# Four layers on a residual stream: the last return, local attention and routing as one stage of two batch groups

## The diff under test

The restore stage, the four local-attention stages and the four single-route stages, and the helpers they used, are removed. One stage takes their place: two groups of two batches (eight tiles each) go through the same steps, and every engine issues the steps of both groups in one fixed order, sorted by slot numbers. All 32 row returns stand first in GpSimd's order; the first multiplication of a mix and both normalizations are applied on ScalarE. The sum of residual and bias that a mix is added to is made inside the second mixture, half a batch in each of eight blocks. The core of the diff, without the removed lines:

```diff
-def sparse_mixture_stage(nc, m, tag, tiles, blocks, place, tokens, table, results, w1, b1, w2, b2):
+def sparse_mixture_stage(nc, m, tag, tiles, blocks, place, tokens, table, results, w1, b1, w2, b2, aside=None):
...
         @block.vector
         def _(dve):
+            link = linker(dve, k["step"])
+
...
                 if i + 1 < blocks:
                     take_tokens(i + 1)
+                if aside is not None:
+                    aside(link, i)
                 for t in range(nt):
...
+def final_phase(nc, m, loc, w, results, tokens, table):
+    G, NB = 2, B // 2
+    NG2 = NB * NT
+    SHARED = 4
+    order = Order()
+    for g in range(G):
+        at, mixed = 30 * g, 20 * g
+        for t in range(NG2):
+            for c in range(2):
+                order.put(mixed + 2.5 * t + 1.25 * c, "return", g, 2 * t + c)
+            order.put(mixed + 2.5 * t + 4.5, "mix", g, t)
+        for h in range(2):
+            order.put(mixed + 2.5 * (4 * h + 3) + 4.7, "mstat", g, h)
+            order.put(at + 34 + 1.5 * h, "lstat", g, h)
+            order.put(at + 74 + 1.5 * h, "pstat", g, h)
+        order.put(at + 24.5, "mcentre", g)
+        order.put(at + 27.5, "mroot", g)
+        order.put(at + 30, "mlast", g)
+        order.put(at + 37, "lroot", g)
+        order.put(at + 77, "proot", g)
+        for i in range(NB):
+            order.put(at + 40 + 2.4 * i, "lapply", g, i)
+            order.put(at + 80 + 2.4 * i, "papply", g, i)
+            order.put(at + 80.1 + 2.4 * i, "pcopy", g, i)
+            for c in range(DC):
+                order.put(at + 42.5 + 2.4 * i + 0.6 * c, "lturn", g, DC * i + c)
+                order.put(at + 82.5 + 2.4 * i + 0.6 * c, "pturn", g, DC * i + c)
+        order.put(at + 46, "lscore", g)
+        for i in range(NG2 // 2):
+            order.put(at + 48 + i, "lc", g, i)
+            order.put(at + 67.5 + i, "lout", g, i)
+            order.put(at + 69.5 + i, "ladd", g, i)
+        order.put(at + 54, "lsoft", g)
+        order.put(at + 58, "lweigh", g)
+        for i in range(NB):
+            order.put(at + 64 + 0.5 * i, "lal", g, i)
+        order.put(at + 86, "plogit", g)
+        order.put(at + 89, "psoft", g)
+        order.put(at + 91, "pchoose", g)
+        order.put(at + 94, "prank", g)
+        order.put(at + 95, "pplace", g)
+        order.put(at + 98, "pscatter", g)
+    order.close()
+    STEPS, upto = order.steps, order.upto
+
...
+        @block.gpsimd
+        def _(pool):
+            for kind, g, n in STEPS:
+                if kind == "return":
+                    t, c = n // 2, n % 2
+                    nc.gpsimd.indirect_dma_start(
+                        out=k["pairs"][:, g, t, c, :], out_offset=None, in_=results[:, :],
+                        in_offset=bass.IndirectOffsetOnAxis(ap=m.pair_rows[:, g * NG2 + t, c:c + 1], axis=0))\
+                        .then_inc(here[g * NG2 + t], 16)
+                elif kind == "pscatter":
+                    pool.wait_ge(k["ptargeted"], g + 1)
+                    for t in range(NG2):
+                        u = g * NG2 + t
+                        nc.gpsimd.indirect_dma_start(
+                            out=table[:, :], out_offset=bass.IndirectOffsetOnAxis(ap=k["targets"][:, g, t:t + 1], axis=0),
+                            in_=m.token_ids[:, u:u + 1], in_offset=None).then_inc(k["scattered"], 16)
+            pool.wait_ge(k["scattered"], 16 * G * NG2)
+
...
+            for kind, g, n in STEPS:
+                if kind in ("lturn", "pturn"):
+                    i, c = n // DC, n % DC
+                    pe.wait_ge(k["lapplied" if kind == "lturn" else "papplied"], upto(kind[0] + "apply", g, i))
+                    bank = take_bank(kind, g, n)
+                    for t in range(NT):
+                        ins = nc.tensor.transpose(bank[:, t * P:(t + 1) * P], k["n"][:, g, NT * i + t, c * P:(c + 1) * P],
+                                                  m.ident[:])
+                    ins.then_inc(k["lturned" if kind == "lturn" else "pturned"], 1)
...
+                elif kind == "lscore":
+                    pe.wait_ge(k["lnt_out"], upto("lturn", g, NB * DC - 1))
+                    bank = take_bank(kind, g, n)
+                    for i in range(NB):
+                        b = NB * g + i
+                        for t in range(NT):
+                            at = (NT * i + t) * NW
+                            for c in range(DC):
+                                ins = nc.tensor.matmul(bank[:, at:at + NW], k["nt"][:, g, i, c, t * P:(t + 1) * P],
+                                                       loc.keys[:, c, b * NW:(b + 1) * NW], start=(c == 0),
+                                                       stop=(c == DC - 1))
+                    ins.then_inc(k["lscored"], 1)
+                elif kind == "lc":
+                    if g:
+                        pe.wait_ge(k["ltanhed"], upto("lout", g - 1, n))
+                    bank = m.ps[:, n, :]
+                    i, first = n * 2 // NT, n * 2 % NT
+                    for h in range(2):
+                        for c in range(DC):
+                            nc.tensor.matmul(bank[:, h * D:(h + 1) * D],
+                                             k["nt"][:, g, i, c, (first + h) * P:(first + h + 1) * P], loc.c[:, c, :],
+                                             start=(h == 0 and c == 0), stop=False)
...
+                elif kind == "plogit":
+                    pe.wait_ge(k["pnt_out"], upto("pturn", g, NB * DC - 1))
+                    bank = take_bank(kind, g, n)
+                    for t in range(NG2):
+                        for c in range(DC):
+                            ins = nc.tensor.matmul(bank[:, t * E2:(t + 1) * E2],
+                                                   k["nt"][:, g, t // NT, c, t % NT * P:(t % NT + 1) * P],
+                                                   w.gate3[:, c, :], start=(c == 0), stop=(c == DC - 1))
+                    ins.then_inc(k["plogged"], 1)
...
+            def identity(g, i, shift, rs, done):
+                for t in range(NT * i, NT * i + NT):
+                    ins = nc.scalar.activation(k["n"][:, g, t, :], sums_t[g][:, t, :], ACT.Identity,
+                                               bias=shift[:, g, t:t + 1], scale=rs[:, g, t:t + 1])
+                ins.then_inc(done, 1)
+
+            for kind, g, n in STEPS:
+                if kind == "mix":
+                    u = g * NG2 + n
+                    act.wait_ge(here[u], 32)
+                    nc.scalar.activation(k["mix"][:, g, n, :], k["pairs"][:, g, n, 0, :], ACT.Copy,
+                                         scale=m.pair_weights[:, u, 0:1]).then_inc(k["mixed"], 1)
+                elif kind == "lapply":
+                    act.wait_ge(k["lrooted"], g + 1)
+                    identity(g, n, k["lshift"], k["lrs"], k["lapplied"])
+                elif kind == "papply":
+                    act.wait_ge(k["prooted"], g + 1)
+                    identity(g, n, k["pshift"], k["prs"], k["papplied"])
...
+            for kind, g, n in STEPS:
+                mine = slice(g * NG2, (g + 1) * NG2)
+                x, base = sums_t[g], base_t[g]
+                if kind == "mix":
+                    u = g * NG2 + n
+                    dve.wait_ge(k["mixed"], upto(kind, g, n))
+                    link(v.scalar_tensor_tensor(k["mix"][:, g, n, :], k["pairs"][:, g, n, 1, :], m.pair_weights[:, u, 1:2],
+                                                k["mix"][:, g, n, :], ALU.mult, ALU.add))
+                elif kind == "mstat":
+                    stats(k["mix"][:, g], n, g)
+                    if n == 1:
+                        means(g, k["mmv"])
+                elif kind == "mcentre":
+                    for t in range(NG2):
+                        ins = v.scalar_tensor_tensor(k["mix"][:, g, t, :], k["mix"][:, g, t, :], k["mmv"][:, g, t, 0:1],
+                                                     m.ln2_g[:], ALU.subtract, ALU.mult)
+                    link(ins)
+                elif kind == "mroot":
+                    root(g, k["mrs"], k["mmv"])
+                elif kind == "mlast":
+                    for t in range(NG2):
+                        ins = v.scalar_tensor_tensor(x[:, t, :], k["mix"][:, g, t, :], k["mrs"][:, g, t:t + 1], base[:, t, :],
+                                                     ALU.mult, ALU.add)
+                    link(ins)
+                elif kind == "lstat":
+                    stats(x, n, g)
+                    if n == 1:
+                        means(g, k["lmv"])
+                elif kind == "lroot":
+                    root(g, k["lrs"], k["lmv"])
+                    shifted(g, k["lshift"], k["lmv"], k["lrs"], k["lrooted"])
...
+                elif kind == "ladd":
+                    dve.wait_ge(k["ltanhed"], upto("lout", g, n))
+                    two = x[:, 2 * n:2 * n + 2, :]
+                    v.tensor_tensor(two, two, k["mix"][:, g, 2 * n:2 * n + 2, :], ALU.add)\
```

(170 more changed lines are left out.)

174 lines of the change are left out of this document (added).

## The program it belongs to

```python
def L2_ffn(x):                      # third layer, second half: two of 8 experts for each token
    y = x + layernorm(attn(x), ln1_g, ln1_b)
    topv, topi = jax.lax.top_k(y @ gate_W, 2)
    ...
    moe = jnp.einsum('ne,end->nd', combine, eo)
    return y + layernorm(moe, ln2_g, ln2_b)

def L3_xcond(encoder_outputs, h):   # fourth layer, first half: attention within a window
    score = jnp.einsum('nqh,hk,nlk->nql', h, W_a, encoder_outputs)
    align = jax.nn.softmax(jnp.where(mask, -1e9, score), axis=2) * gauss
    context = jnp.einsum('nql,nlh->nqh', align, encoder_outputs)
    return jnp.tanh(jnp.concatenate([context, h], axis=2) @ W_c.T)

def L3_ffn(inputs):                 # fourth layer, second half: one expert, 320 places each
    probs = jax.nn.softmax(tokens @ gate_w.T, axis=-1)
    expert_idx = jnp.argmax(probs, axis=-1)
    ranks = jnp.cumsum(one_hot(expert_idx), axis=0) - 1.0
    keep = (ranks < capacity) * mask
    ...

x = x + L2_ffn(layernorm(x))
x = x + L3_xcond(ctx_1024, layernorm(x))
x = x + L3_ffn(layernorm(x))
```

## The kernel as it stood

| what | value |
|---|---|
| median of 3 runs | 2140.26 us (2139.3 to 2146.31) |
| the profiled execution: time, span | 2145.86 us, 2144.3 us |
| PE busy | 1617.1 us (75%) |
| VectorE busy | 925.9 us (43%) |
| ScalarE busy | 732.4 us (34%) |
| GpSimd busy | 672.1 us (31%) |
| granted TensorE clock, mean of the span | 0.866 |

### Its profile

How to read it: one execution, slowest core, us unless ns; L and a number is a source line. 1 busy time by engine, 2 the same in 40 slices (tenths; PEclk the granted TensorE clock), 3 DMA queues, 4 the chain that set the end, 5 groups by cost and what they waited for, 6 DMA issues and landing times. The chain is left out here.

```text
span 2144.3 us, 25843 instructions
## 1 busy us (share of the span) xinstructions
PE 1617.1 (75%) x8296; PEld 992.3 (46%) x8296; DVE 925.9 (43%) x2500; ACT 732.4 (34%) x1298; POOL 672.1 (31%) x1150
## 2 busy tenths in 40 slices
PE   5798988989996879368789861999999322337993
PEld 3333333333333556244444441888888322235772
DVE  3466666666674644325566751101111456530011
ACT  2365665665564124124545540222222000001210
POOL 3533554463200634435243213221220122205102
PEclk9899999999998889578899985999999655558997
DMA  5633123132403435153242202565564010105432
GB/s 165 90 49 61 31 43 49 31 55 37 61 2 117 59 89 129 50 59 60 41 70 31 41 21 79 187 201 178 189 200 150 25 30 30 30 10 167 148 111 86
DMA packets 155045, 174.78 MB, mean 82 GB/s; under 512 B 30632, under 2 KB 138717, under 8 KB 154913
## 3 DMA queue, kind: packets, MB, share of 16 engines
q1 hardware_dynamic: 138113, 145.13, 28.6%
q0 software_dynamic: 14208, 25.53, 4.7%
q10 hardware_dynamic: 2592, 2.49, 0.4%
HBM read 111.00 MB, written 23.36 MB: 63 GB/s over the span
## 5 line engine op out<-in xcount | busy, mean ns | idle before, releaser
L1812 DVE TENSOR_REDUCE ctxat_mx<-banks 128x1 f32<-128x512 f32 x512 | 334.0, 687 | 190.1 <-PE banks L1590 189.5
L1760 ACT ACTIVATE ctxat_probs<-banks 128x1024 f32<-128x1024 f32 x256 | 261.0, 1023 | 177.1 <-PE banks L1611 172.2
L1061 ACT ACTIVATE mx_hidden<-banks,mx_b 128x256 f32<-128x256 f32 (+1 forms) x248 | 120.9, 487 | 444.5 <-PE banks L1036 444.5
L1048 PE MATMUL banks<-mx_w,mx_hidden 128*128 128x256 f32 (+1 forms) x1120 | 251.2, 382 | 4.0 <-ACT mx_hidden L1061 1.2
L1036 PE MATMUL banks<-mx_xt,mx_w 128*128 128x256 f32 (+1 forms) x992 | 236.9, 397 | 9.0 <-DMA mx_b<-in_m_b 9.0
L1048 PEld LDWEIGHTS banks<-mx_w,mx_hidden 128*128 128x128 f32 (+1 forms) x1120 | 202.8, 184 | 46.2 <-ACT mx_hidden L1061 10.2
L1036 PEld LDWEIGHTS banks<-mx_xt,mx_w 128*128 128x128 f32 x992 | 189.8, 192 | 51.3 <-issue 13.4
L1590 PE MATMUL banks<-ctxat_ks,ctxat_qs 99*128 99x512 bf16 x512 | 190.1, 390 | 29.9 <-DVE ctxat_mx L1812 25.5
L2413 DVE TENSOR_REDUCE causal_mx<-banks 128x1 f32<-128x128 f32 (+3 forms) x256 | 119.4, 487 | 116.3 <-PE banks L2175 113.4
L1611 PE MATMUL banks<-ctxat_qs,ctxat_ks 101*128 101x512 bf16 x512 | 154.9, 384 | 3.2 <-DMA ctxat_qs<-ctxat_mt 2.6
L969 POOL DMA_INDIRECT mx_xg<-tokens,mx_ids x70 | 68.7, 981 | 270.7 <-PE banks L1022 217.4
(11 more groups left out here) (515 smaller groups left out, 2648.0 us busy)
## 6 DMA issues: line engine op xcount, KB each, us to landing
mx_w<-in_m_w SPq DMA_DIRECT2D x62, 1024.0 KB, 6.9
ctxat_ks<-ctxat_kp SPq DMA_DIRECT2D x96, 128.0 KB
ctxat_qs<-ctxat_qp SPq DMA_DIRECT2D x96, 128.0 KB, 4.6
results<-mx_res SPq DMA_DIRECT2D x62, 128.0 KB, 1.8
causal_ks<-causal_kp SPq DMA_DIRECT2D x48, 128.0 KB, 4.6
causal_qs<-causal_qp SPq DMA_DIRECT2D x48, 128.0 KB, 7.0
results<-expert_res SPq DMA_DIRECT2D x46, 128.0 KB, 2.2
mx_b<-in_m_b SPq DMA_DIRECT2D x31, 128.0 KB, 7.2
```

Source lines behind the costliest of these rows:

```text
L1048: ins = nc.tensor.matmul(m.ps[0:tiles[t], 6 + u % 2, 0:D], k["hidden"][:, i % 2, f, starts[t]:starts[t] + tiles[t]], k["w2"][:, i % 2, f, ...
L1061: nc.scalar.activation(k["hidden"][:, i % 2, f, :], m.ps[:, 2 + n % 4, 0:rows], ACT.Relu, bias=k["b1"][:, i % 2, f:f + 1]).then_inc(k["rel ...
L1760: nc.scalar.activation(k["probs"][:, u % 4, :, :], m.ps[:, at:at + 2, :], ACT.Exp)\
L1812: v.tensor_reduce(k["mx"][:, g % 2, n // HG % NT, n % HG:n % HG + 1], m.ps[:, u % 2, :], AX_X, ALU.max)\
```

## On the chip

The kernel now needs 3.6% less time.

| what | before | after |
|---|---|---|
| median | 2142.98 us (4 runs, 2139.3 to 2146.31) | 2065.57 us (4 runs, 2063.5 to 2069.06) |
| ratio, 95% interval | 1 | 0.9642 [0.9626, 0.9658] |
| span of the profiled execution | 2144.3 us | 2067.5 us |
| VectorE busy, instructions | 925.9 us, 2500 | 884.0 us, 2304 |
| mean granted TensorE clock | 0.866 | 0.881 |

A forecast was written before the change was run, and what follows sets the result against it. Where the change acts, latency was taken to bound the kernel, not an engine. 249 us (243.5 and four scatters) become about 160, so 2140 becomes 2051; predicted 2050 us, 2026 to 2070 in 8 of 10 cases.

The forecast's parts named there:

- Bound by latency, not by an engine: From first restore step to last routing target, 243.5 us, TensorE and VectorE wait for each other through most of it.
- The short steps are halved: In the new stage, roots, softmaxes and ranks cover two batches, halving the number of short dependent steps; no separate size given.
- One group alone about 98 us: One group of two batches, running alone through the new stage, was estimated to take about 98 us.
- the last target at 150 us: With the second group starting 20 to 30 us later, following the slots put the new stage's last routing target at 150 us.
- its scores: The first group reaches its attention scores at some 45 us, after returns, mix, four steps over eight tiles and two roots.
- its logits: A group's logits in the new stage take about 7.2 us, twice the 3.58 us of one batch.
- An engine's fixed order lets a late group hold up the other: In the new stage, each engine's fixed order lets a late group delay the other: last target 150 us, ideal near 130.
- Residual sums in idle time of the mixture cost nothing: The residual sums, moved into the second mixture, go into idle time of VectorE and should cost nothing.
- Eight scatters instead of four, 5 us more: Behind the last routing target stand eight scatters instead of four, adding 5 us.

## Review

### Why the prediction was right

The measured 2065.57 us lies in the stated range of 2026 to 2070; the likeliest value, 2050 us, was too fast by 16 us.

**The main cause.** The kernel became faster mainly because a chain of short dependent steps between the second and the third mixture is now run twice, for two batches at a time, in place of four times. With everything else as in the changed kernel but no overlap of groups, groups of one batch took 2125.14 us and groups of two 2087.3 us: 37.8 us, about half of the gain (the kernel before took 2144.55 us beside these runs). In the chain it is 47.1 us (220.5 to 173.4 us from the stage's start to the last routing target), of which the longer end behind the last target takes back 9.3. VectorE's busy time falls by 24.7 us between these two, and the logits on TensorE take 5.8 us less, at a higher granted clock (0.82 and 0.89 in place of 0.50); the other waits were not told apart. Overlapping the two groups gives the next 21.7 us (2087.3 to 2065.57). The single stage, returns issued early, the moved residual sums and the steps that ScalarE took over, together, give 19.4 us (2144.55 to 2125.14). These four were not all told apart: VectorE had waited 21.3 us at the bounds of the stages, and with the sums put back into the new stage the changed kernel took 7.8 us longer. Four groups of one batch with overlap were not run: the shares hold for widening first and overlapping after, and how much overlap alone would give stays open.

**Bound by latency, not by an engine: right.** The forecast had the engines waiting for each other through most of the stretch between the mixtures. TensorE kept the same products (75.2 us busy before, 67.8 after), and even VectorE, the busiest, was busy for only 53% of the stretch before and 47% after, while 79.8 us of its 258.2 went.

**The short steps are halved: right, and not sized on its own.** The forecast added up the new chain and did not say what the halving was worth; it turned out to be the largest part. A step of an inverse root takes 0.17 us on 128 x 4 values and 0.17 us on 128 x 8, so the second batch rides free. The Trainium skill, page "VectorE: DVE Perf Modes", section "Rules for kernel authors", says of chained VectorE operations to minimize the number of operations and not of semaphores; by that rule, the traces agree: with no overlap, groups of one batch needed 494 VectorE instructions of 108.6 us and groups of two 348 of 84.0 us.

**One group alone about 98 us, the last target at 150 us: right in sum, in part by luck.** Without overlap the first group had its targets after 95.6 us. Inside, terms were off both ways: its scores began after 48.0 us in place of 45, and its logits took 4.45 us in place of 7.2. With overlap the last target came at 150.0 us; that it met the forecast so closely is luck, as the 20 us for the groups' holding each other up followed from slot numbers and not from rows.

**An engine's fixed order lets a late group hold up the other, 150 in place of the ideal 130: the mechanism is seen, its price in part.** The first group's targets came after 117.4 us (1794.19 - 1676.81) in the changed kernel and after 95.6 without overlap: with the second group's steps in between they came 21.8 us later. ScalarE's timeline of the changed kernel has an exponential of the second group behind copies of the first:

```profile
1778.40 1.09 ACT L2427 ACTIVATE final_nt<-banks 128x512 f32<-128x512 f32 x2 [10.17 <-PE banks L2339]
1779.37 0.63 ACT L2431 ACTIVATE final_ex<-final_sc 128x512 f32<-128x512 f32 x1
```

Those copies waited 10.17 us for TensorE, which was busy with an output product of the second group, 9.21 us long:

```profile
1768.72 9.21 PE L2361 MATMUL banks<-l_wc,final_nt 128*128 128x256 f32 x32
1777.77 1.91 PE L2339 MATMUL banks<-ident,final_n 128*128 128x128 f32 x16
```

VectorE had the exponential's input ready at 1771.8 us and then waited 8.21 us for its result:

```profile
1780.04 0.69 DVE L2518 TENSOR_REDUCE final_sums<-final_ex 128x8 f32<-128x512 f32 x1 [8.21 <-ACT final_ex L2431]
```

Whether another order would give the 20 us back was not tried.

**Residual sums in idle time of the mixture cost nothing: right.** A block of the second mixture lasts 14.64 us with them and 14.65 without, and from its second block to its last sum 329.51 us pass either way.

**Eight scatters instead of four, 5 us more: this term was mis-sized.** The issues did cost 5.1 us more (last target to end of the last issue: 10.1 us, before 5.0). But the wait from the last issue to the third mixture's first load grew too, from 9.47 to 18.15 us, and I had left it at its old size. The end behind the last target is thus 13.7 us longer, not 5. With only four scatters at the end, in groups of one batch without overlap, the wait was 13.09 us, and 17.31 in groups of two. So 4.2 to 5.1 of the 8.7 us come with the four scatters more. The other 3.6, by which 13.09 stands above the old 9.47, come with the new stage and stay open: with 32 further unused semaphores the wait was only 0.4 us longer (18.52 us; without them it was 17.3 to 18.2 in the runs with eight scatters), so their number is not the cause. With these 8.7 us my sum would have given 2060 us; the kernel before measured 2.7 us higher beside the changed one than in the runs that the forecast started from, and the 2.4 us that are left are less than the spread of the runs (2063.5 to 2069.06).

### What to carry to other kernels

Where a stretch is a chain of short steps and its engines mostly wait for each other, look first for more rows per step: it gave 37.8 us here, and overlapping the two widened chains another 21.7. When you widen a step, size what drains at its end too: more transfers in one burst make the wait behind the last issue longer, beyond the time of the issues. Work put into idle time of VectorE can still delay transfers that GpSimd issues then: it was free in the mixture, where no wait hung on the slower issue, and not at the start of the new stage, where the first rows came 2.7 us later.

### What the runs showed of the hardware

A GpSimd issue of an indirect transfer took 0.95 us, but 2.58, 2.01, 1.99 and 2.02 us beside VectorE's sums of two inputs of 128 x 2048 values (2.29 us each), with the residual sums put back into the new stage. In the changed kernel three scatters took 1.38 to 1.40 us beside 0.69 us sums of 128 x 512 values, and before, a return took 1.73 us beside a sum of 1.23 us. In all eight cases the issue ended 0.81 to 0.84 us after the end of the sum that was running when it began (the first at 1674.52, the sum at 1673.69 us): it was held until that sum ended, and the length of the sum set how long. The gathers in the second mixture, 1.43 us beside its 0.69 us sums, fit nearly (1375.52, 0.89 us after the sum). The Trainium skill, page "SBUF — State Buffer", section "SBUF: two separate sides", tells of a pair of ports that VectorE and GpSimd share, held for a whole instruction and taken also by a VectorE operation with two SBUF inputs, the latter only against a GpSimd operation that reads SBUF. The rows agree in kind, as these longer issues stand beside such sums and end with them; no run here shows what the issue reads, and none changed the kind of operation to test it.

Scatters of 128 rows of one number each are issued every 1.27 us, and the wait from the last issue to the next stage's first load grows with their number: in the new stage it was 13.09 us after a burst of four and 17.3 to 18.5 us after a burst of eight.
